# Attention: POOL's addition of probabilities ahead of its sine product in a step that has both

## The diff under test

In POOL's loop over the steps, the sine product stands behind the additions of the same step. In a step that has both, the addition is issued first; the other steps keep their order.

```diff
             for g in range(FIRST, LAST):
-                if item_at(g - TERM_AFTER) is not None:
-                    sin_term(*item_at(g - TERM_AFTER))
                 for at in POOL_SUMS:
                     U = unit_at(g, at)
                     if U is not None and at in pool_sums(U):
                         add(U, list(pool_sums(U)).index(at), pool_sums(U)[at])
+                if item_at(g - TERM_AFTER) is not None:
+                    sin_term(*item_at(g - TERM_AFTER))
                 if unit_at(g, SPLIT_LOW_AT) is not None and unit_at(g, SPLIT_LOW_AT) >= 2:
                     split_low(unit_at(g, SPLIT_LOW_AT))
```

## What the kernel has to compute

```python
x = x + 0.5 * ffn(layernorm(x))          # mixture of experts, 64 experts
x = x + attention(layernorm(x))
x = x + 0.5 * ffn(layernorm(x))

# attention, 16 heads of 64:
qkv = x @ qkv_w + qkv_b
r0 = t0 * cos - t1 * sin                 # rope, on q and k
r1 = t1 * cos + t0 * sin
attn = softmax(einsum('bhqd,bhkd->bhqk', q, k) / sqrt(64))
out = einsum('bhqk,bhkd->bhqd', attn, v) @ out_w + out_b
```

## Baseline

| | us |
|---|---|
| median of 3 runs (lowest, highest) | 501.62 (500.15, 502.83) |
| the profiled execution's own time | 503.24 |
| its span, slowest core (all cores) | 501.5 (490.9 to 501.5) |
| PE busy | 459.4 (92%) |
| DVE busy | 351.9 (70%) |
| ACT busy | 288.2 (57%) |
| POOL busy | 273.2 (54%) |
| POOL L886, sine product, x21 | 30.4 busy, 51.3 idle before it, for a DMA |
| POOL L897, addition of probabilities, x29 | 70.7 busy |

### Profiler output for the unedited kernel

How to read it: one execution, slowest core, us unless ns; L and a number is a source line. 1 busy time by engine, 2 the same in 40 slices (tenths; PEclk the granted TensorE clock), 3 DMA queues, 4 the chain that set the end, 5 groups by cost and what they waited for, 6 DMA issues and landing times. The chain is left out here.

```text
span 501.5 us, 7381 instructions; the slowest of 8 cores (490.9 to 501.5 us)
## 1 busy us (share of the span) xinstructions
PE 459.4 (92%) x2324; PEld 312.9 (62%) x2324; DVE 351.9 (70%) x601; ACT 288.2 (57%) x473; POOL 273.2 (54%) x199
## 2 busy tenths in 40 slices
PE   4978999999999889779999899989999987999996
PEld 3756788888887656544444455444455565778874
DVE  5779877777776688588677777778731476388663
ACT  3965666666665456435655556554543337867763
POOL 1448876666664312138585949586782101387663
PEclk9999999999999999699999999999999998999999
DMA  6208476665462101111121212111110016296510
GB/s 177 67 22 209 120 186 172 178 172 158 127 185 108 29 0 46 29 38 37 33 64 44 53 44 53 46 51 45 33 23 0 23 45 215 56 270 196 136 43 21
DMA packets 30646, 44.53 MB, mean 89 GB/s; under 512 B 9168, under 2 KB 20560, under 8 KB 30480
## 3 DMA queue, kind: packets, MB, share of 16 engines
q1 hardware_dynamic: 30608, 44.06, 33.1%
HBM read 37.83 MB, written 0.68 MB: 77 GB/s over the span
## 5 line engine op out<-in xcount | busy, mean ns | idle before, releaser
L303 POOL TENSOR_TENSOR ffn_h_lo<-ffn_h,ffn_h_hi 128x512 fp32r<-128x512 f32 x60 | 78.0, 1301 | 53.2 <-ACT ffn_h_hi L367 53.2
L1104 DVE TENSOR_REDUCE attn_mx<-attn_max 128x2 f32<-128x1024 f32 x60 | 73.2, 1221 | 43.2 <-PE attn_max L1278 42.7
L979 ACT ACTIVATE arena<-attn_st 128x1024 f32<-128x1024 f32 x64 | 63.9, 1025 | 38.2 <-PE attn_st L1329 37.9
L530 PE MATMUL ffn_bank<-ffn_x_hi,ffn_w_hi 128*128 128x512 f32 x192 | 77.2, 402 | 3.2 <-ACT arena L383 2.8
L531 PE MATMUL ffn_bank<-ffn_x_hi,w_lo 128*128 128x512 f32 x192 | 76.8, 400 | 0.0
L532 PE MATMUL ffn_bank<-ffn_x_lo,ffn_w_hi 128*128 128x512 f32 x192 | 75.6, 394 | 0.0
L897 POOL TENSOR_TENSOR arena<-arena 128x1024 f32<-128x1024 f32 x29 | 70.7, 2439 | 7.3 <-ACT arena L979 5.2
L451 DVE TENSOR_TENSOR ffn_sgc<-ffn_bank,ffn_cw_wide 128x512 f32<-128x512 f32 x72 | 49.7, 690 | 34.5 <-ACT ffn_bank L393 33.9
L367 ACT ACTIVATE ffn_h_hi<-ffn_h 128x512 fp32r<-128x512 f32 x96 | 60.1, 626 | 16.8 <-DVE ffn_h L454 15.1
L393 ACT ACTIVATE ffn_bank<-ffn_bank 128x512 f32<-128x512 f32 x72 | 41.9, 582 | 45.3 <-PE ffn_bank L532 45.0
L1341 PE MATMUL attn_o_ps<-arena,attn_vp 128*64 128x512 f32 x256 | 61.6, 602 | 1.9 <-DVE x_sb L1058 1.9
(11 more groups left out here) (216 smaller groups left out, 832.7 us busy)
## 6 DMA issues: line engine op xcount, KB each, us to landing
ffn_cw_wide<-routing SPq DMA_DIRECT2D x72, 256.0 KB, 4.2
ffn_raw<-in_w_pairs SPq DMA_DIRECT2D x64, 192.0 KB, 6.8
arena<-arena SPq DMA_DIRECT2D x84, 64.0 KB, 2.0
attn_rden<-softmax_sums SPq DMA_DIRECT2D x14, 128.0 KB, 2.9
arena<-in_rope SPq DMA_DIRECT2D x1, 1024.0 KB, 6.2
attn_w_raw<-in_w_kq SPq DMA_DIRECT2D x7, 128.0 KB, 3.3
x_sb<-in_x SPq DMA_DIRECT2D x2, 256.0 KB, 3.2
arena<-in_w_v SPq DMA_DIRECT2D x1, 512.0 KB, 6.7
```

The costliest lines, as they stand in the source:

```text
L303: nc.gpsimd.tensor_tensor(h_lo[:, i % H_RING, :], src, h_hi[:, i % H_RING, :].bitcast(F32), ALU.subtract).then_inc(lo_done, 1)
L530: nc.tensor.matmul(out, hi, mov_hi, start=first, stop=False, **kw)
L979: nc.scalar.activation(p[:, g % RING, :, :], st[g % 2][:], ACT.Exp, scale=HD ** -0.5).then_inc(exp_done, 1)
L1104: nc.vector.tensor_reduce(mx[:, qt, :, kh], max_out(U, n)[:], AX.X, ALU.max).then_inc(max_read, 1)
```

## Forecast, written ahead of the run

TensorE was taken to set the pace in attention, six units of about 24 us. Terms 3 x -0.3 + 0.3 - 2 x 0.4 + 0.6 gave about -0.8 us; likeliest 501.0 us, from 498.6 to 505.5.

## Timing with the edit

Slower: a run takes 0.88% more time than it did.

The change made the kernel slower: 505.74 us median of 5 runs (504.74 to 506.43) against 501.54 us (499.45 to 502.83) for the kernel before, a ratio of 1.0088 with a 95% interval of 1.0057 to 1.0119. The span of the profiled execution is 503.0 us (496.4 to 503.0 over the cores). In the attention part the granted clock was 1.00 before and after.

A forecast was written before the change was run, and what follows sets the result against it.

The forecast's parts named there:

- What the change moves: POOL, once in each of six units: block 4's addition (about 2.4 us) goes first, nearly fitting the 3.10 us DMA idle.
- The first sine product: POOL, first key half: ends 1.25 us later, near 277.75; its DVE reader starts near 277.8 instead of 278.10.
- The second cosine product: DVE, second key half, at 284.04: need not wait for POOL's sine product; gains 0.4 us in two units, costs 0.6 elsewhere.
- the strongest way to the other side: POOL's last addition (283.85) starts ahead of DVE's cosine product (284.04), holding it about 2 us; kernel at 507 us.
- The price of the hold: Raw row copy and the scores waiting for it come 1.2 us later, in four to six units.
- The rest of the sum: Over six units: TensorE's waits 3 x -0.3 + 0.3, cosine products -2 x 0.4 + 0.6, about -0.8 us.

## Review

### Why the prediction was wrong

The prediction was 501.0 us (498.6 to 505.5), no difference to speak of; measured were 505.74 us. One step decided it: in the new order POOL's last addition of a unit (block 7) starts just ahead of DVE's cosine product of the second key half and holds it for about 2.2 us. The prediction took it that this product would be free.

- **What the change moves: right.** The prediction said that the order differs in one place of each of six units, where POOL idles for a DMA ahead of the sine product of the first key half, and that the addition of block 4 nearly fits in that hole. POOL's idle time ahead of its sine products fell from 51.3 to 31.3 us.
- **The first sine product: right, in a unit looked at closely.** POOL's sine product of the first key half was to end 1.25 us later, and its reader on DVE (the sum of the two rope terms) to start 0.3 us earlier, since the cosine product beside it is held less. Measured from the start of ACT's exponential of step 4 in the same unit, the sine product ended 1.12 us later (5.62 us behind it, 4.50 before) and the reader started 0.38 us earlier (5.72, 6.10 before). TensorE's wait for the high part of these keys fell from 1.29 to 0.93 us.
- **The second cosine product: this step failed.** The prediction said that DVE's cosine product of the second key half "need not wait" for the sine product once POOL is a place ahead, and counted a gain of 0.4 us in two units. It was free of the second sine product, but it met the last addition. The forecast had this addition due at 283.85 and the cosine product at 284.04, in the order that does harm, told it as the strongest way to the other side (507 us, which lies outside its own range), and yet summed as if the cosine product came first. Its working of these times was also loose: a start at 284.26, moved 2.4 less 1.25 us earlier, is 283.1, and not the 282.6 that it gave for the second sine product; and it left the cosine product at 284.04, though the chain ahead of it was to gain 0.3 us. On the chip the cosine product came 0.37 us earlier against the same exponential. The addition started at 282.52 and the cosine product at 282.54, and the product lost 2.23 us. Of 48 such meetings on the 8 cores 45 went that way, 42 of them with a duration of 2.5 us or more in place of 0.69 us. **This hold is the cause of the loss:** with POOL's last addition made to wait for the cosine product in the new order, and nothing else changed, the kernel took 499.65 us (ratio to the kernel before 0.9961, 0.9934 to 0.9988) in place of 505.74 us (1.0088, 1.0057 to 1.0119). The same wait in the old order, where the addition came about 1.9 us behind the cosine product, moved nothing (502.07 us, 1.0006, 0.9989 to 1.0023).
- **The price of the hold: right in size, too small in its chance.** It was put at 1.2 us a unit, in four to six units, through ACT's copy of the raw query rows and the scores that wait for it, and it came in nearly all six. Measured are 1.2 us (units of 24.8 us against 23.6 us where the cosine product came first), but only about 0.7 us of them through that copy: with the raw copy put ahead of the high part on ACT, units took 24.1 us and the kernel 503.0 us. The rest goes with TensorE's wait for DVE's reduction behind the cosine product (0.44 us, or 1.33 us in the last unit), which the prediction did not name; no run took that wait out alone.
- **The rest of the sum: right in sign, too small by half.** All else was to give about 0.8 us, 0.6 us of it at TensorE's wait for the first key half. With the hold taken out, the six units lasted 138.0 us against 139.6 us before, so it gave 1.6 us. That wait alone fell from 5.28 to 4.16 us over the six units; the other 0.5 us were not taken apart.

The Trainium skill, page "SBUF — State Buffer", section "Who interferes with whom", says that a DVE instruction with two SBUF inputs contends with a GpSimd instruction that reads SBUF, that the port pair which the two share is an exclusive lock, and that issue order decides who blocks. The trace agrees: in one and the same meeting the loser changed with the order, DVE's product lasting 2.92 us behind POOL's addition, and POOL's addition lasting 2.92 us behind DVE's product (0.69 us). It fits on the inputs as well. DVE's addition of the two rope terms, which has one input in SBUF and one in PSUM, took 0.70 us at 276.59 while POOL's additions ran.

### What to carry to other kernels

Before an engine's work is moved into one of its idle gaps, follow every later instruction of that engine that moves forward with it, and ask which instruction of the other engines it now starts in front of. Where two of them exclude each other, the short one on the path should go first: here a wait that keeps the long, uncritical one back costs POOL 0.7 us, which it has to spare, and saved 1.2 us in a unit with the hold. If rows put two such starts within a few tenths of a microsecond of each other, the sum has to be made for both orders, and the one that the rows show belongs in the forecast.

### What the runs showed that was not expected

The kernel before had the same kind of hold. Its cosine product of the second key half took 1.45 to 1.88 us in 21 of 48 cases, and in the new order with the last addition held back it took 0.69 us in all 48. In the profile such holds count as busy time: DVE, with the same work, was busy for 351.9 us before, 356.5 us after, and 345.4 us with the addition held back (each on the slowest core).

The two starts do not meet by scattered chance. In most units of the kernel after they lie within 0.03 us of each other (282.52 and 282.54, 355.69 and 355.71, 332.13 and 332.13), and in the new order with the last addition held back POOL's second sine product ends at 281.61 and the cosine product starts at 281.58. Both may follow from the same earlier event, the end of the first sine product: POOL by its own queue, DVE by way of ACT and TensorE. This is argued from the program's order and was not tested.
